# A two-layer graph network: the first three gathered groups of layer 1 read a second table with three zero blocks, the missing rows come from one-hot products

### Which function is being tuned?

```python
# layer 0
e = relu(cat(x[dst], x[src], edge_attr, u[0]) @ W1.T + b1)
agg = segment_sum(e, dst)
x = layernorm(x + relu(cat(x, agg, u[0]) @ W2.T + b2))
# layer 1
m = relu(cat(x[src], x[dst], edge_attr) @ msg_w1 + msg_b1) @ msg_w2 + msg_b2
mean = segment_sum(m, dst) / max(count(dst), 1)        # 0 where no edge ends
x = layernorm(x + relu(cat(x, mean) @ upd_w1 + upd_b1) @ upd_w2 + upd_b2)
```

### What was edited?

A third table, tabE, gets the same Q rows of layer 1 as tabQ[1], but only of the units up to u = 11 (blocks 0 to 45); its last three blocks (46, 47, 48) are filled with zeros at the start. The gathers of layer 1's first three groups (EARLY = 3) read tabE and wait only for its stores; all later ones read tabQ[1] as before. VectorE builds, for each of the three groups and each of the three open blocks, a one-hot matrix of 128 x 512 from the groups' source numbers, which are broadcast to all partitions by one load, and TensorE adds the missing rows from the Q rows in SBUF: twelve f32 products of 128x128 by 128x128 in each of the three groups. In DUE, unit 11's copies of layer 0 come one group earlier, unit 12's root, norm, first and second one group later, and unit 12's steps of layer 1 move later too.

```diff
--- before.py
+++ after.py
@@ -40,6 +40,7 @@
 R_C = 3
 RAW = 5
 UPFRONT = 1
+EARLY = 3
 SPACED = 3
 PF = R_Q
 NBIG = 13400
@@ -89,10 +90,13 @@
 AFTER = [{"y0": 0, "x1t": 3, "q1": 5, "root": 1, "norm": 2, "xt": 4, "copies": 6, "mid": 8, "p_store": 10,
           "first": 1, "second": 2, "rest": 7, "lo": 9},
          {"hidden": 1, "y1": 3, "relu": 2, "root": 4, "norm": 5, "mean": 0, "first": 4, "second": 5}]
-LAST_BUT_ONE = [{"y0": 1, "x1t": 4, "q1": 5, "root": 1, "norm": 2, "xt": 5, "copies": 7, "mid": 9, "p_store": 11,
-                 "first": 1, "second": 2, "rest": 7, "lo": 10},
-                {"hidden": 2, "y1": 2, "relu": 1, "root": 2, "norm": 3, "mean": 1, "first": 2, "second": 3}]
-DUE = [{k: [BASE[u] + (LAST_BUT_ONE if u == NU - 2 else AFTER)[l][k] for u in range(NU)] for k in AFTER[l]} for l in range(2)]
+LAST_BUT_ONE = [{"y0": 1, "x1t": 4, "q1": 5, "root": 2, "norm": 3, "xt": 5, "copies": 7, "mid": 9, "p_store": 11,
+                 "first": 2, "second": 3, "rest": 7, "lo": 10},
+                {"hidden": 2, "y1": 3, "relu": 2, "root": 7, "norm": 8, "mean": 1, "first": 5, "second": 7}]
+LAST_BUT_TWO = [{**AFTER[0], "copies": 5}, AFTER[1]]
+STEPS = [AFTER] * (NU - 3) + [LAST_BUT_TWO, LAST_BUT_ONE, AFTER]
+DUE = [{k: [BASE[u] + STEPS[u][l][k] for u in range(NU)] for k in AFTER[l]} for l in range(2)]
+OPEN = UN[NU - 2][0]
 LAST = BASE[-1]
 
 
@@ -129,6 +133,7 @@
 
         tabP = [nc.dram_tensor(f"tabP{l}", [NT, 3 * D], BF16) for l in range(2)]
         tabQ = [nc.dram_tensor(f"tabQ{l}", [NP, D], F32) for l in range(2)]
+        tabE = nc.dram_tensor("tabE", [NP, D], F32)
         sumD = [nc.dram_tensor(f"sumD{l}", [NA, D + 1], F32) for l in range(2)]
 
         bank = [ctx.enter_context(nc.psum_tensor(f"bank{i}", [P, 512], F32)) for i in range(8)]
@@ -159,6 +164,8 @@
         flagI = sb("flagI", [1, 1], I32)
         stat = sb("stat", [P, 6])
         vio = sb("vio", [P, 6])
+        srcB = sb("srcB", [P, EARLY * GE], I16)
+        openI = sb("openI", [P, NB - OPEN])
         srcR = sb("srcR", [P, RAW * J], I32)
         vsum = sb("vsum", [P, 1])
         BIG = sb("BIG", [P, NBIG])
@@ -302,14 +309,14 @@
         def q_count(i):
             return 16 * sum(tiles(x % NG) for x in range(i % R_Q, i + 1, R_Q))
 
-        def gathers(e, l, g0, g1):
+        def gathers(e, l, g0, g1, table):
             for g in range(g0, g1):
                 i = l * NG + g
                 if i >= R_Q:
                     e.wait_ge(fs["tt"], i - R_Q + 1)
                 for j in range(tiles(g)):
                     p = VP if g == NG - 1 and j == VJ else P
-                    e.indirect_dma_start(Q[0:p, i % R_Q, j, :], None, tabQ[l][:, :],
+                    e.indirect_dma_start(Q[0:p, i % R_Q, j, :], None, table[:, :],
                                          bass.IndirectOffsetOnAxis(ap=srcE[0:p, g, j:j + 1], axis=0)).then_inc(f_q[i % R_Q], 16)
 
         def raw_gathers(e):
@@ -319,6 +326,8 @@
                                          bass.IndirectOffsetOnAxis(ap=srcR[:, g * J + j:g * J + j + 1], axis=0)).then_inc(f_q[g], 16)
 
         s_rr, s_rt, s_xg, s_rp, s_raw = (sem(n) for n in ("s_rr", "s_rt", "s_xg", "s_rp", "s_raw"))
+        s_ze, s_sb, s_te = (sem(n) for n in ("s_ze", "s_sb", "s_te"))
+        s_tabE = sems("s_tabE", R_U)
         s_id, s_cst, s_wq, s_src, s_wl, s_row, s_dst, s_bas, s_cb, s_xn, s_z, s_zero, s_lim, s_ac, s_fl, s_ix, s_wr = (
             sem(n) for n in ("s_id", "s_cst", "s_wq", "s_src", "s_wl", "s_row", "s_dst", "s_bas", "s_cb", "s_xn", "s_z", "s_zero",
                              "s_lim", "s_ac", "s_fl", "s_ix", "s_wr"))
@@ -363,6 +372,8 @@
             e.wait_ge(s_zero, 1)
             for t in tabP:
                 e.dma_start(t[NP:NT, :], zero[:, :].bitcast(BF16)).then_inc(s_z, 16)
+            e.dma_start(tabE.rearrange("(p b) d -> p b d", b=NB)[:, OPEN:NB, :],
+                        zero[:, 0:D].unsqueeze(1).broadcast_to([P, NB - OPEN, D])).then_inc(s_ze, 16)
             pieces_sync(e, 0, 0, UPFRONT, p0["lo"])
             ea_load(e, 1)
             bc_load(e, 1)
@@ -443,7 +454,7 @@
             raw_gathers(e)
             e.wait_ge(s_ix, 4)
             stored(e, s_tabQ[0])
-            gathers(e, 0, RAW, PF)
+            gathers(e, 0, RAW, PF, tabQ[0])
 
         def start_vector(e):
             cnt = [0]
@@ -484,6 +495,9 @@
                 e.tensor_reduce(vsum[:, :], vio[:, :], AX, ALU.add).then_inc(s_flag, 1)
 
             e.memset(AC[:, 0, :], 0.0).then_inc(s_ac, 1)
+            e.wait_ge(s_cst, 4)
+            for b in range(NB - OPEN):
+                e.tensor_scalar(openI[:, b:b + 1], iotap[:, :], float((OPEN + b) * P), None, ALU.add)
             flat = srcE[:, :, :].rearrange("p g j -> p (g j)")
             for c in range(0, NC, 2):
                 n = CH[c][1]
@@ -908,6 +922,7 @@
         fuT, at = carve(at, [512])
         find, at = carve(at, [512], BF16)
         fPT = fO
+        TE = dstE[:, :, :].rearrange("p g j -> p (g j)")[:, 0:(NB - OPEN) * GE].bitcast(F32).rearrange("p (b e) -> p b e", e=GE)
 
         v_C, v_st, v_s, v_cn, v_tt, v_rl, v_A, v_ag = (fs[n] for n in ("C", "st", "s", "cn", "tt", "rl", "A", "ag"))
         u_y, u_f, u_v, u_var, u_sd, u_nm, u_n, u_t, u_tc, u_q, u_qv, u_o = (
@@ -968,6 +983,7 @@
                     if i == ROWS_FREE:
                         stored(e, s_tabP[0])
                     if i == LQ * R_EA:
+                        e.dma_start(srcB[:, :], a["srcB"].broadcast_to([P, EARLY * GE])).then_inc(s_sb, 16)
                         e.dma_start(X[:, :, :].rearrange("p b d -> p (b d)"), a["xN"]).then_inc(s_xn, 16)
                     if i == NG:
                         units_stored(e, s_tabP[1])
@@ -980,9 +996,13 @@
                 e.wait_ge(u_o[h], 16 * len(range(h, NU, 2)))
 
         def fast_gpsimd(e):
-            gathers(e, 0, PF, NG)
+            gathers(e, 0, PF, NG, tabQ[0])
+            e.wait_ge(s_ze, 16)
+            for h in range(R_U):
+                e.wait_ge(s_tabE[h], 16 * len(range(h, NU - 2, R_U)))
+            gathers(e, 1, 0, EARLY, tabE)
             units_stored(e, s_tabQ[1])
-            gathers(e, 1, 0, NG)
+            gathers(e, 1, EARLY, NG, tabQ[1])
 
         def fast_tensor(e):
             def y0_features(u):
@@ -1061,6 +1081,17 @@
                 for k in range(n):
                     last = e.matmul(bank[o][:, k * D:(k + 1) * D], fuT[:, k * P:(k + 1) * P], uw2, start=(k == 0), stop=(k == n - 1))
                 last.then_inc(u_y, 1)
+
+            def open_rows(g):
+                if g == 0:
+                    e.wait_ge(u_qv, NU)
+                e.wait_ge(s_te, g + 1)
+                for j in range(J):
+                    for b in range(OPEN, NB):
+                        u = NU - 1 if b == UN[NU - 1][0] else NU - 2
+                        last = e.matmul(bank[(NG + g) % R_C][:, j * D:(j + 1) * D], TE[:, b - OPEN, j * P:(j + 1) * P], fPT[:, u % R_U, b - UN[u][0], :],
+                                        start=False, stop=(j == J - 1 and b == NB - 1))
+                return last
 
             def rows_product(c):
                 b, n = CH[c]
@@ -1090,7 +1121,9 @@
                         for j in range(tiles(g)):
                             if j == tiles(g) - 1 and i >= 4 and windows_done(i - 3) > windows_done(i - 4):
                                 e.wait_ge(v_ag, windows_done(i - 3))
-                            last = e.matmul(bank[i % R_C][:, j * D:(j + 1) * D], ST[0:K, i % R_ST, j * P:(j + 1) * P], PB[0:K, w % R_PB, :], start=False, stop=(j == tiles(g) - 1))
+                            last = e.matmul(bank[i % R_C][:, j * D:(j + 1) * D], ST[0:K, i % R_ST, j * P:(j + 1) * P], PB[0:K, w % R_PB, :], start=False, stop=(j == tiles(g) - 1 and not (l == 1 and g < EARLY)))
+                        if l == 1 and g < EARLY:
+                            last = open_rows(g)
                         last.then_inc(v_C, 1)
                     if 2 <= g < NG + 2:
                         i = l * NG + g - 2
@@ -1153,8 +1186,12 @@
                     stored(e, s_tabP[0])
                 if u >= R_U:
                     e.wait_ge(s_tabQ[1][u % R_U], 16 * (u // R_U))
+                    e.wait_ge(s_tabE[u % R_U], 16 * (u // R_U))
                 e.copy(fPT[:, u % R_U, 0:n, :], bank_rows(unit_bank(0, "q1", u), n)).then_inc(u_qv, 1)
                 e.wait_ge(u_qv, u + 1)
+                if u < NU - 2:
+                    b = UN[u][0]
+                    e.dma_start(tabE.rearrange("(p b) d -> p b d", b=NB)[:, b:b + n, :], fPT[:, u % R_U, 0:n, :]).then_inc(s_tabE[u % R_U], 16)
                 e.dma_start(q_rows(1, *UN[u]), fPT[:, u % R_U, 0:n, :]).then_inc(s_tabQ[1][u % R_U], 16)
 
             def hi(u):
@@ -1318,6 +1355,13 @@
                 e.wait_ge(p_mid, u + 1)
                 e.tensor_tensor(fP3[:, u % R_U, 0:n, 2 * D:3 * D], bank_rows(3, n), fP3[:, u % R_U, 0:n, D:2 * D], ALU.subtract).then_inc(p_lo, 1)
 
+            def open_hot(g):
+                if g == 0:
```

(10 more changed lines are left out.)

### Where does the old version spend its time?

One profiled execution on the slowest core, in us unless ns is written; L12 is line 12 of the kernel. 1 busy time (PEld: TensorE's weight loads), 2 busy tenths in 40 slices (PEclk: granted clock), 3 DMA queues, 4 the chain that ended last, 5 costly groups with the idle time before them and its releaser, 6 DMA issues.

```text
span 4728.0 us, 45633 instructions
## 1 busy us (share of the span) xinstructions
PE 3373.3 (71%) x16809; PEld 3148.6 (67%) x16809; DVE 1581.8 (33%) x3628; ACT 593.7 (13%) x1017; POOL 2962.6 (63%) x3156
## 2 busy tenths in 40 slices
PE   4777767777677777767847777676767766776777
PEld 4667666676676776767736666666666666666666
DVE  4333333333333333333423332332323222332233
ACT  1111101111111111111111111111111111111111
POOL 6666666666666666666456666666666666666664
PEclk7655555555555555555555555555555555555556
DMA  6444333333344433434323333333333344343433
GB/s 208 121 127 123 113 114 116 117 114 117 112 127 122 122 118 106 138 106 124 122 81 119 114 112 114 113 116 114 114 117 116 116 119 119 118 120 113 124 119 90
DMA packets 255492, 559.60 MB, mean 118 GB/s; under 512 B 131030, under 2 KB 150977, under 8 KB 230300
## 3 DMA queue, kind: packets, MB, share of 16 engines
q1 hardware_dynamic: 132280, 331.61, 21.2%
q0 software_dynamic: 100032, 205.00, 16.7%
q10 hardware_dynamic: 22948, 20.00, 1.3%
HBM read 536.89 MB, written 19.45 MB: 118 GB/s over the span
## 4 chain that ended last, share of the span: by engine, by line
PE 61%; issue 25%; another core or an unknown queue 10%; DVE 1%; DMA 1%; SPq 1%; ACT 0%; DVEq 0%; ACTq 0%
PE bank L1088 27%; PE bank L1104 24%; PE bank L1093 7%; DMA BIG<-in_dstR 1%; PE bank L1006 1%; PE bank L993 1%; PE bank L1031 0%; PE bank L1025 0%; PE bank L1036 0%; DVE BIG L1358 0%; PE bank L1062 0%; PE bank L1049 0%; SPq L978 0%; PE bank L1107 0%
## 5 line engine op out<-in xcount | busy, mean ns | idle before, releaser
L312 POOL DMA_INDIRECT Qr<-tabQ,srcE x3106 | 2940.6, 947 | 1718.1 <-issue 886.6
L1088 PE MATMUL bank<-wall,BIG 128*128 128x128 f32 x6252 | 1595.8, 420 | 412.7 <-issue 396.5
L1104 PE MATMUL bank<-BIG 128*128 128x42 f32 x6252 | 1434.7, 387 | 552.6 <-issue 550.3
L1104 PEld LDWEIGHTS bank<-BIG 128*128 128x128 f32 x6252 | 1392.8, 313 | 572.2 <-issue 570.1
L1088 PEld LDWEIGHTS bank<-wall,BIG 128*128 128x128 f32 x6252 | 1384.9, 315 | 469.1 <-issue 468.5
L1358 DVE TENSOR_TENSOR BIG<-bank,Qr 128x512 f32<-128x512 f32 (+1 forms) x782 | 536.0, 685 | 2156.1 <-remote 1669.9
L1250 ACT ACTIVATE BIG<-BIG 128x512 f32<-128x512 f32 (+1 forms) x782 | 492.2, 629 | 3784.1 <-DVE BIG L1358 3150.9
L1093 PE MATMUL bank<-BIG 126*128 126x128 bf16 x3126 | 506.5, 299 | 268.0 <-issue 258.0
L1093 PEld LDWEIGHTS bank<-BIG 126*128 126x128 bf16 x3126 | 379.2, 141 | 355.2 <-issue 295.7
L1265 DVE TENSOR_TENSOR BIG<-bank,BIG 126x512 bf16<-126x512 f32 x782 | 531.6, 680 | 94.9 <-DMA BIG<-in_dstR 67.4
L1378 DVE TENSOR_TENSOR AC<-AC,bank 128x84 f32 (+1 forms) x526 | 112.7, 214 | 803.2 <-remote 571.2
(11 more groups left out here) (132 smaller groups left out, 610.3 us busy)
## 6 DMA issues: line engine op xcount, KB each, us to landing
BIG<-in_eaT SPq DMA_DIRECT2D x194, 1024.0 KB
BIG<-in_dstR SPq DMA_DIRECT2D x194, 504.0 KB
Qr<-tabQ,srcE POOLq DMA_INDIRECT x3106
BIG<-tabP SPq DMA_DIRECT2D x526, 31.5 KB
tabP<-BIG ACTq DMA_DIRECT2D x22, 384.0 KB
tabQ<-BIG ACTq DMA_DIRECT2D x17, 256.0 KB
X<-in_xN SPq DMA_DIRECT2D x1, 3136.0 KB
out<-BIG ACTq DMA_DIRECT2D x11, 256.0 KB
```

Of the source, the lines that this page charges most:

```text
L312: e.indirect_dma_start(Q[0:p, i % R_Q, j, :], None, tabQ[l][:, :], bass.IndirectOffsetOnAxis(ap=srcE[0:p, g, j:j + 1], axis=0)).then_inc(f ...
L1088: e.matmul(bank[i % R_C][:, j * D:(j + 1) * D], f_eaT[:, k % R_EA, (g % LQ * J + j) * P:(g % LQ * J + j + 1) * P], wc[l], start=(j == 0), ...
L1104: last = e.matmul(sums[:, 0:W], M[:, i % R_M, j, :], S[:, hot(i), j, :], start=(j == 0 and first_of(i)), stop=(j == n - 1 and last_of(i)))
```

### What were the times without the change?

| | us |
|---|---|
| time, median of 3 runs | 4748.34 (4741.13 to 4759.19) |
| profiled execution: time / span | 4729.77 / 4728.0 |
| TensorE matmuls busy | 3373.3 (71%) |
| TensorE weight loads busy | 3148.6 (67%) |
| GpSimd busy | 2962.6 (63%) |
| VectorE busy | 1581.8 (33%) |
| ScalarE busy | 593.7 (13%) |
| granted TensorE clock, mean | 0.54 of full speed |

### Did it help?

Run time stayed within half a per cent, down by 0.3%.

| | before | after |
|---|---|---|
| time, median of 20 runs each | 4737.67 us (4725.99 to 4759.19) | 4721.28 us (4711.15 to 4747.57) |
| ratio, 95% interval | | 0.997 (0.9958 to 0.9982) |
| profiled execution: time / span | 4729.77 / 4728.0 us | 4724.59 / 4722.8 us |

The prediction added its sum to 4748.34 us, the median of three runs; over 20 runs the kernel before has 4737.67 us. Timed twice more on other chips it came out at 0.9989 (0.9972 to 1.0006) and 0.9977 (0.9962 to 0.9993); the mean of the three, weighted by their intervals, is 0.9976, 11 us. Single executions of one kernel lie up to 36 us apart, so the 5 us between the two profiled ones say nothing, and the traces are compared by stretches.

The account below looks back on a forecast made before the run. The prediction took TensorE to be the short engine at the start of layer 1, with its first product waiting for P rows. It summed 14 - 3 - 4 = +7 us, 0.15%, to 4755 us, in 8 of 10 cases 4725 to 4782 us.

Parts of the forecast that it names:

- +14 us for the added products: First three groups of layer 1: 72 added passes take 18.4 or 10.3 us by clock; half at each gives about 14 us.
- 4 us for the new order: Layer end: Q rows copied ahead of a relu remove TensorE's 2.89 us wait and perhaps 1 us more, about 4 us.
- about 3 us are to be won: Start of layer 1: gathers move about 15 us ahead, but TensorE still waits for P rows until 2386.31; about 3 us gained.
- run on meanwhile and fill their ring: Layer 1, 2395 to 2453: gathers continue while TensorE runs only 35 passes in 58 us, though nothing in the profile holds it.
- TensorE is the engine that is short in this stage, so nearly all of it counts: Start of layer 1: nearly all time of the 72 added passes, 18.4 or 10.3 us by clock, lengthens the kernel.
- The way to the other side: TensorE's 58 us crawl in layer 1 answers to idling and bursts before; idle time filled, it halves, ending near 4720 us.

### Why was the prediction wrong?

The prediction summed +14 us for the added products, -3 us for the earlier gathers and -4 us for the new order, and forecast 4755 us, 0.15% slower, with a range from 4725. The kernel took 4721 us, 0.3% faster (0.9958 to 0.9982 of before); two more timings gave 0.9989 and 0.9977. Some 11 us of the distance to the forecast are the base alone: the sum was added to 4748 us, the median of three runs, where 20 runs have 4738 us. The rest, from 7 us more to 16 us less, lies in the terms.

**The main cause: GpSimd starts layer 1's gathers earlier.** With the second table and its products but the old order, the kernel is at 0.9981 of before (0.9966 to 0.9995). With everything of the change except the early start it is at 1.0005 (0.9991 to 1.002) and in a second timing 0.9988 (0.9971 to 1.0004), together, weighted by the intervals, 0.9998, against 0.9976 for the whole change in three: 10 us, between 4 and 17 by the intervals. The traces say the same without their overlap: in the stretch from the addition of layer 0's last group to that of layer 1's fourth, five kernels with late gathers took 83.5 to 85.5 us, five with early ones 74.0 to 76.8 us. Over the fifth to twentieth group of layer 1 the whole change is 9 us ahead of its form with gathers held back, on average (123.9 against 132.9 us after that last addition).

**Step that failed first: "about 3 us are to be won" by earlier gathers.** It asked which wait ends the first addition of layer 1: the gathered rows, 3 us after the product. That was right for the first group of the kernel before and did not price what follows. What follows is a slow spell of TensorE, 35 passes in 58 us in the kernel before. The prediction took the spell for something that gathers have no part in, as they "run on meanwhile and fill their ring". The traces show that the spell ends when they have filled it. The timeline before, the end of the long spell:

```profile
2444.50 0.23 PE L1104 MATMUL bank<-BIG 128*128 128x42 f32 x1 [2.57 <-issue]
2447.30 0.23 PE L1104 MATMUL bank<-BIG 128*128 128x42 f32 x1 [2.57 <-issue]
2450.10 0.23 PE L1104 MATMUL bank<-BIG 128*128 128x42 f32 x1 [2.57 <-issue]
2452.20 0.23 PE L1104 MATMUL bank<-BIG 128*128 128x42 f32 x1 [1.87 <-issue]
...
2455.00 1.24 PE L1088 MATMUL bank<-wall,BIG 128*128 128x128 f32 x5 [0.33 <-issue]
```

and GpSimd beside it:

```profile
2445.91 0.94 POOL L312 DMA_INDIRECT Qr<-tabQ,srcE  x1 [0.30 <-issue]
...
2455.28 0.94 POOL L312 DMA_INDIRECT Qr<-tabQ,srcE  x1 [8.43 <-DVE BIG L1358]
```

GpSimd issues 52 gathers without a pause from 2382.11, 1.25 us each, until the ring has no room at 2446.9; TensorE's last gap of 2.57 us ends 3 us later, and from 2455.0 on its passes come together again. It is the same in the steady state, on a smaller scale:

```profile
2530.12 0.37 PE L1088 MATMUL bank<-wall,BIG 128*128 128x128 f32 x1 [1.72 <-issue]
2532.23 0.37 PE L1088 MATMUL bank<-wall,BIG 128*128 128x128 f32 x1 [1.74 <-issue]
2532.93 0.57 PE L1088 MATMUL bank<-wall,BIG 128*128 128x128 f32 x1 [0.33 <-issue]
2534.32 0.37 PE L1088 MATMUL bank<-wall,BIG 128*128 128x128 f32 x1 [0.82 <-issue]
2535.72 0.37 PE L1093 MATMUL bank<-BIG 126*128 126x128 bf16 x2 [1.03 <-issue]
2536.43 0.39 PE L1093 MATMUL bank<-BIG 126*128 126x128 bf16 x2 [0.33 <-issue]
```

```profile
2532.15 0.95 POOL L312 DMA_INDIRECT Qr<-tabQ,srcE  x1 [0.30 <-issue]
2537.53 0.95 POOL L312 DMA_INDIRECT Qr<-tabQ,srcE  x1 [4.44 <-DVE BIG L1358]
```

The pause begins at 2533.1 and TensorE is at full pace 3 us later. Counted over the timelines of the kernel before, away from the layer boundary (200 to 2300 and 2500 to 4600 us), TensorE has 158 spells of four or more gaps of at least 0.4 us that the profile puts to nothing, 8 us long in the median and at most 14.1 us. 156 of them end within 3.6 us of the beginning of a GpSimd pause, and no gap begins more than 4 us into a pause, though 53 of the 189 pauses last longer. Four in five of the spells begin 13 to 16.5 us after GpSimd's last pause ended, that is 11 to 14 gathers into its stream. In GpSimd's long pause before layer 1, 49.20 us, there is no such gap. At the boundary GpSimd's long wait has let the ring run empty, so the refilling lasts 65 us and the spell 59 us, from 2395.8 to 2455.0.

The passes are not all of it. The product of the fourth group of layer 1, whose addition ends the stretch, has its last passes before the spell, and VectorE's addition of it waits all through it:

```profile
2394.99 0.39 PE L1093 MATMUL bank<-BIG 126*128 126x128 bf16 x4
...
2454.32 0.69 DVE L1358 TENSOR_TENSOR BIG<-bank,Qr 128x512 f32<-128x512 f32 x1 [45.37 <-remote]
```

Its four gathers were issued by 2401.8. TensorE's semaphore events for finished products stand in the trace at 2407.39, for the group before, and next at 2454.29, 59 us after these passes; the ends of passes are modelled, so whether the product or only the signal came late can't be told.

A gather issued before the boundary shortens the refilling. Counted from layer 0's last addition, the gathers start 11.7 us earlier with the change and lose 6.3 us again in GpSimd's second pause, so their stream is 5 us ahead; the stretch shows 9 us, and the rest is not accounted for. Taking the wait away altogether was worth 27 us (0.9943, 0.9927 to 0.996), with the fourth group added 11 us after the first product instead of 68 us.

**Step that failed second: "TensorE is the engine that is short in this stage, so nearly all of it counts".** The size of the products was right: 24 passes of one group took 2.94 to 5.49 us where they ran together, 12 to 15 us for three groups. Their price was not: TensorE is short of time only outside the spell. With gathers held back, 174 passes took 84 us with all products and 131 took 85 us with 33 of the 36 left out. In the whole time, leaving them out gives 0.9982 against 0.9988 with gathers held back, and 0.9963 against 0.9976, the latter the mean of three timings on other chips, with early ones: 3 to 6 us. The intervals resolve neither that from nothing nor, by themselves, from the 13 us that 33 products would be by the prediction. The traces say more: over layer 1's fifth to twentieth group leaving them out saves 3 us with gathers held back (130.0 against 132.9) and 2 us with early ones (121.9 against 123.9).

**Step that stays open: 4 us for the new order.** Alone it measured 0.9988 (0.9972 to 1.0005), 6 us less, from 13 less to 2 more. In its trace the wait of 2.89 us for the relu is gone, and one of 1.25 us for VectorE stands in its place. After layer 0's last addition the traces show no gain from it: over layer 1's fifth to twentieth group 130.0 us against 128.9 alone, and with the second table 123.9 against 120.1 without it.

**The way to the other side was named.** The prediction gave 4720 us for the case that the spell answers to what TensorE does just before and shrinks to half when its idle time is filled. The spell did shrink, from 59 us to 17 us of slow passes (2415.4 to 2432.2) behind an idle time of 9.06 us. That 4721 us came out is luck all the same: the prediction meant 28 us off 4748, and the change took 16 us off 4738. That filling TensorE's idle time is worth anything is not shown either: with the gathers held back the same products shorten the slow passes to some 31 us, but 12.17 us of idle time stand before them, and the stretch stays at 84 us.

**What the early start costs.** In the kernel before, GpSimd is silent while the last units of layer 0 pass through all engines, and they pass quickly: TensorE's first product of layer 1 follows layer 0's last addition after 15.8 us (2386.31 less 2370.52), and in the four other kernels with late gathers after 15.5 to 16.4 us. With early gathers and the new order it takes 24.4 to 25.1 us (in the changed kernel 2393.57 less 2368.48), with early gathers and the old order 18.0 us. So part of what the early start wins is given back, most of it only together with the new order, and more early groups need not win more.

**What stays open.** Why TensorE slows while GpSimd issues gathers without a pause is not shown; the order of events is (the pause first, then the end of the spell), and that the long spell went away when the ring was full as layer 1 began. The granted clock does not tell it: it is 0.50 through most of the long spell (0.54 on average from 2395 to 2453) and 0.50 in the quick stretch behind it. The profile lists TensorE's instruction blocks as DMA packets of the "instruction" queue, 134 in 4728 us, one each 35 us; the spells come each 27 us (158 in 4200 us), so the trace does not tie them to one another. The Trainium skill, in "Runtime: NRT & Kernel Launch", section "Instruction fetch mechanics", says that the sequencer fetches blocks of 256 instructions by its own DMA queue and that crossing a block is mostly hidden; the size agrees with this trace (2.20 MB in 134 packets, 16 KB each), and whether a fetch is hidden behind running gathers no run here shows. That was not tried. The first addition of layer 1 in the changed kernel came 8 us after the last passes of its product (2408.45 against 2400.2); there too TensorE's semaphore event stands just before it, at 2408.43, and why it came so late is not shown.

### What carries over to other kernels?

Where a ring is filled ahead by one engine, its level at a stage's boundary can be worth more than the first item's latency (here 9 us against 3): price an early start by how long the refilling holds others up, not by the wait that ends the first item. Work added to an engine costs less than its busy time in a stretch in which that engine does not run at its pace anyway (here 2 to 6 us for 13); price it from the passes per us of that very stretch. And where single executions scatter by more than the effect, compare the time between two fixed points of the work in the traces, over several end points: here ten traces split into 74 to 77 and 83 to 86 us, while the intervals of the whole time overlapped.

### What did the runs show of the hardware?

TensorE's idle time that the profile puts to nothing ("issue", 25% of the chain before) is not spread evenly. It comes in spells in which single passes follow each other at 0.7, 1.4, 2.1 or 2.8 us, and 156 of 158 spells away from the boundary ended within 3.6 us of a pause in GpSimd's stream of indirect DMAs, while the granted clock was 0.50 both in the long spell from 2399 us on and in the quick stretch behind it. A stream of 52 such DMAs without a pause, 65 us, went with TensorE at a sixth of its pace, 35 passes in 58 us against 166 in the next 44 us. In the same stream the semaphore event of a product came 59 us after its last recorded passes.
